# A softmax buffer with the tap outside and the pixel inside, in an eight-core attention and convolution kernel

## The chip, the cores and the metric

The kernel runs on all 8 cores of one Trainium2 chip. Each core takes 4 of the 32 images and the cores don't speak to each other. The time is in device microseconds of the slowest core; the time of the kernel before is the median of 3 runs. A core has a matrix engine (TensorE, PE), a vector engine (VectorE, DVE), an activation engine (ScalarE, ACT), a general one (GpSimd, POOL), and a queue for transfers (SyncE, SP). The working memory SBUF and the accumulation memory PSUM both have 128 partitions; what follows is about the layout inside a partition of SBUF.

## The reference

The input x is 32 images of 56 x 56 pixels and 96 channels, fp32. First a group normalization and outlook attention (12 heads, 3 x 3 window, stride 2), then a group normalization and a depthwise 3 x 3 convolution with the signs of the weights, each added to its input:

```python
v = x @ W_v                                          # x is normalized by groups of 3 channels
v_un = 3x3 patches of v at stride 2                  # 28*28 pixels, 9 taps, 12 heads, 8 channels
x_pool = mean of x over 2x2 pixels                   # 28*28 pixels
a = x_pool @ W_a + b_a                               # 12 heads x 9 queries x 9 taps for each pixel
a = softmax(a * 8 ** -0.5, axis=-1)                  # over the 9 taps
out = einsum('bnpqk,bnpkd->bnpqd', a, v_un)          # weighted sum over the taps, for each query
y = out folded back by adding the 9 queries at their places
x = x + (y @ W_o + b_o)
x = x + depthwise_conv3x3(group_norm(x), sign(w))
```

The softmax over the 9 taps is where the changed buffer is used. An image has 784 pooled pixels, 108 pairs of head and query, and 9 taps.

## The kernel before

An image is worked in two halves: h = 0 has 15 rows of 28 pooled pixels (420), h = 1 has 14 rows (392). The partitions of the softmax buffer `att` are the 108 pairs of query and head (`QN`); inside a partition lie 420 pixels and, for each, 9 taps. There are two such buffers, used by the halves in turn. Each core's fourth image (number 0, `SHARED`) is not worked alone: its heads ride beside the other three images in spare partitions, so that its softmax comes first and its results are stored in memory and read back. The halves come in the order `HALVES`: images 0 and 1 alternate, then 2, then 3.

The softmax of a half goes through these steps, each with a semaphore of its own (`after(...)` waits for the steps named):
- `log`, `logr` (L605, L607): PE multiplies the pooled pixels by the weights of tap k into a PSUM bank; ACT or DVE writes the bank with its bias into `att` at tap k, for all pixels of the half. Nine of them.
- `max` (L1073): DVE reduces a third of the pixels (140 or 112) over the 9 taps into `top`.
- `sub` (L576): POOL or DVE subtracts `top`, repeated over the taps (`over_taps`), from a ninth of the pixels (1 or 2 rows, 28 or 56 pixels; 252 or 504 elements).
- `exp` (L977): ACT, in place, a third at a time. `sum` (L1079): DVE reduces again. `inv` (L1085) and `up` (L982): DVE's reciprocal and ACT's scaling of `top`.
- `mul` (L583): POOL or DVE multiplies a ninth by `top`.
- `high` (L614 on ACT, L616 on DVE): a third is rounded to f16 into `parts[0]`, whose layout has the tap outside and the pixel inside. `low` (L592): POOL or DVE writes what is left of a ninth into `parts[1]`, also f16.
- `stack` (SP): transfers from `parts` to the operand of the products.

The products of a half (32 of them, `SLOTS` and `BODY`) are three steps: `bcast` (L1220), PE spreads the weights over the channels into PSUM; `product` (L1098), DVE multiplies them by the values; `pre` (L879) on POOL adds the two terms of most products; `add` (L1237), PE multiplies by the output weights and accumulates. Four product buffers and two pairs of banks bind these to each other. The convolution's taps (`tap`, L1127 on DVE; `signed` and `ptap` on ACT and POOL) are put between them.

The order on each engine is written out by hand in five long strings (`SYNC`, `TENSOR`, `SCALAR`, `VECTOR`, `GPSIMD`), and each engine works its list in order. The change leaves all five as they are. In the `VECTOR` list stand 24 `max`, 24 `sum`, 13 `logr`, 5 `high` and 16 `low`; in `SCALAR` 59 `logr`, 24 `exp` and 19 `high`; in `GPSIMD` 61 `sub`, 64 `mul` and 56 `low`.

At the end the two buffers serve the last image's convolution: `tail_p` and `tail_sums` are flat views over the first elements of each.

## Time and profile before

| | |
|---|---|
| median of 3 runs | 519.38 us (517.85 to 523.87) |
| the profiled execution | 520.39 us, of which the span of its slowest core, from the first to the last instruction, is 518.6 us |
| spans of the 8 cores | 511.7 to 518.6 us |
| busy of the span | PE 86%, DVE 86%, POOL 73%, ACT 60% |
| mean granted clock of PE, slowest core | 0.904 |
| transfers | 34.51 MB, mean 67 GB/s |

A busy share is the time in which an engine had an instruction in work, over the span. A row of the groups gives the line of the kernel, the engine, the operation, what it writes and reads, its size as partitions x elements, how many there are, their busy time in all with the mean of one in ns, and the idle time before them with what ended it. PEclk is the clock that PE was granted, as a share of the full one.

### The profile page before, as it was taken

Reading aid. Unit: us, or ns where it says so; the run is one execution under the profiler, and the core shown is the slowest. Engines: PE = TensorE matmul, PEld = TensorE weight load, DVE = VectorE, ACT = ScalarE, POOL = GpSimd, SP = SyncE. Lnnn points to the kernel's source line nnn. Section 1 sums busy time; section 2 is a strip of 40 time slices with the busy share of each in tenths; the row PEclk is TensorE's granted clock in tenths of the full one; section 3 lists DMA queues with packets and bytes.
Section 4 is the critical chain, followed back from the end, with each engine's and each line's share of the span. In section 5 each row is a group of like instructions: output and inputs, shape, how many; then the busy total and the mean of one; then the engine's idle time right before and its main releaser. Section 6 shows DMA issues by size and latency. Waiting matters only on the chain. (4 is left out here: it accounts for less than half of the span.)

```text
span 518.6 us, 5741 instructions; the slowest of 8 cores (511.7 to 518.6 us)
## 1 busy us (share of the span) xinstructions
PE 445.9 (86%) x1584; PEld 231.4 (45%) x1584; DVE 446.0 (86%) x540; ACT 310.1 (60%) x423; POOL 379.5 (73%) x412
## 2 busy tenths in 40 slices
PE   5865668699979977998999889989999789998993
PEld 3722223235535433554445445545556334455552
DVE  3149687779978979999979999999999599999896
ACT  5798986874556450549896197534895320067872
POOL 5158666858887779899999999963899576722670
PEclk9995755759979979999999999999999799997997
DMA  7410241451830530044301530333105400020113
GB/s 182 123 28 0 73 143 36 127 145 31 124 57 14 116 65 22 17 110 118 75 4 37 119 98 3 83 94 67 37 0 134 90 5 6 4 61 28 37 57 94
DMA packets 24536, 34.51 MB, mean 67 GB/s; under 512 B 3624, under 2 KB 23024, under 8 KB 24368
## 3 DMA queue, kind: packets, MB, share of 16 engines
q1 hardware_dynamic: 24504, 34.14, 27.7%
q8 instruction: 13, 0.21, 0.2%
q14 instruction: 19, 0.16, 0.1%
HBM read 12.54 MB, written 10.29 MB: 44 GB/s over the span
## 5 line engine op out<-in xcount | busy, mean ns | idle before, releaser
L1237 PE MATMUL acc<-prod,wo 128*128 128x392 f32 x514 | 196.4, 504 | 7.5 <-POOL prod L879 3.6
L1098 DVE TENSOR_TENSOR prod<-bc,VAL 128x784 f32<-128x784 f32 x192 | 179.4, 962 | 18.9 <-PE bc L1220 14.7
L879 POOL TENSOR_TENSOR prod<-prod 128x392 f32<-128x392 f32 x127 | 132.0, 1053 | 43.7 <-DVE prod L1098 43.3
L1237 PEld LDWEIGHTS acc<-prod,wo 128*128 128x128 f32 x514 | 93.6, 192 | 68.6 <-POOL prod L879 16.2
L1220 PE MATMUL bc<-stack,sel 128*128 128x392 f16 x432 | 103.1, 347 | 13.5 <-DVE prod L1098 9.8
L592 POOL TENSOR_TENSOR part<-att,part 108x504 f16<-108x504 f32 (+1 forms) x56 | 67.9, 1226 | 13.8 <-ACT part L614 9.5
L1220 PEld LDWEIGHTS bc<-stack,sel 128*128 128x128 f16 x432 | 39.5, 100 | 84.0 <-DVE prod L1098 33.9
L583 POOL TENSOR_TENSOR att<-att,top 108x504 f32<-108x504 f32 (+1 forms) x64 | 58.7, 936 | 13.0 <-ACT top L982 12.8
L1127 DVE SCALAR_TENSOR_TENSOR strip<-XP,taps,strip 96x448 f32<-96x448 f32 x98 | 66.2, 676 | 0.4
L1196 PE MATMUL side<-pooled,wa 96*108 96x392 f32 (+1 forms) x108 | 57.1, 648 | 7.9 <-ACT att L605 3.0
L576 POOL TENSOR_TENSOR att<-att,top 108x504 f32<-108x504 f32 (+1 forms) x61 | 58.3, 975 | 3.5 <-DVE top L1073 3.0
L605 ACT ACTIVATE att<-side,ba 108x392 f32<-108x392 f32 (+1 forms) x46 | 43.9, 983 | 27.0 <-PE side L1196 26.4
L994 ACT ACTIVATE XN<-acc 32x392 f32<-32x392 f32 x24 | 11.7, 489 | 66.6 <-PE acc L1237 66.3
L614 ACT ACTIVATE part<-att 108x1260 f16<-108x1260 f32 (+1 forms) x19 | 45.2, 2395 | 2.4 <-POOL att L583 2.4
L886 POOL TENSOR_TENSOR X<-X,signed 96x448 f32<-96x448 f32 x32 | 36.3, 1136 | 13.4 <-ACT signed L1015 11.9
L1204 PE MATMUL side<-XN,wv 96*96 96x392 f32 (+1 forms) x64 | 32.8, 622 | 8.0 <-ACT VAL L614 3.9
L1073 DVE TENSOR_REDUCE top<-att 108x140 f32<-108x1260 f32 (+1 forms) x24 | 33.5, 1410 | 5.0 <-ACT att L605 5.0
L977 ACT ACTIVATE att<-att 108x1260 f32<-108x1260 f32 (+1 forms) x24 | 28.9, 1210 | 11.6 <-POOL att L576 11.1
L1196 PEld LDWEIGHTS side<-pooled,wa 96*108 96x108 f32 x108 | 21.5, 215 | 32.0 <-ACT att L605 10.1
L1079 DVE TENSOR_REDUCE top<-att 108x140 f32<-108x1260 f32 (+1 forms) x24 | 33.6, 1405 | 1.9 <-ACT att L977 1.9
L1170 PE MATMUL side<-idn,tok_in 112*96 112x112 f32 x140 | 21.2, 293 | 10.5 <-DMA tok_in<-in_x 6.0
L928 ACT ACTIVATE X<-side 96x448 f32<-96x448 f32 x21 | 19.5, 980 | 10.8 <-PE side L1170 10.6
(112 smaller groups left out, 554.6 us busy)
## 6 DMA issues: line engine op xcount, KB each, us to landing
tok_in<-in_x SPq DMA_DIRECT2D x35, 168.0 KB, 3.9
stack<-part SPq DMA_DIRECT2D x18, 275.3 KB
out<-tok_out SPq DMA_DIRECT2D x28, 168.0 KB, 2.1
stack<-part SPq DMA_DIRECT2D x18, 256.9 KB
part_stash<-part SPq DMA_DIRECT2D x6, 275.3 KB
stack<-part_stash SPq DMA_DIRECT2D x18, 91.8 KB
part_stash<-part SPq DMA_DIRECT2D x6, 256.9 KB
stack<-part_stash SPq DMA_DIRECT2D x18, 85.6 KB
```

The lines of the kernel that those rows point to most:

```text
L576: ins.tensor_tensor(att[b][:, c, :], att[b][:, c, :], over_taps(top[b][:, c]), ALU.subtract).then_inc(done(engine, step), 1)
L583: ins.tensor_tensor(att[b][:, c, :], att[b][:, c, :], over_taps(top[b][:, c]), ALU.mult).then_inc(done(engine, step), 1)
L592: ins.tensor_tensor(low, a4(i, h)[:, :, r], high, ALU.subtract).then_inc(done(engine, step), 1)
L605: ins = nc.scalar.activation(to, source, ACT.Identity, scale=1.0 if scale is None else scale, bias=bias)
L614: ins = nc.scalar.activation(to, source, ACT.Identity)
L879: nc.gpsimd.tensor_tensor(p[:, 0, :], p[:, 0, :], p[:, 1, :], ALU.add).then_inc(done("gpsimd", ("pre",)), 1)
L886: nc.gpsimd.tensor_tensor(y, y, signed[:, pool_taps.index((i, part, n)) % 2, :, :], ALU.add).then_inc(done("gpsimd", ("ptap",)), 1)
L1098: nc.vector.tensor_tensor(prod[:, slot_no(i, g) % PRODUCTS, :, :].rearrange("c a (i j) -> c a i j", j=WIN), b, v, ALU.mult).then_inc(done( ...
L1127: nc.vector.scalar_tensor_tensor(home(i)[:, rows_of_strip(part), :] if last else y, around(i, part, t), sg[:, t:t + 1], y, ALU.mult, ALU.a ...
L1196: nc.tensor.matmul(bank[0:QN, 0:ROWS[h] * WIN], wa[:, k, :, :], pooled[:, 0:ROWS[h], :], start=True, stop=True).then_inc(done("tensor", (" ...
L1220: last = nc.tensor.matmul(banks(i, g)[0:LANES, a, 0:UNIT], sel[:, which, :], stack[h][:, qi, ki * TAPS + kj, si:si + HALF, sj:sj + WIN], s ...
L1237: last = nc.tensor.matmul(acc[0:LANES, 0:UNIT], wo[:, :], prod[:, slot_no(i, g) % PRODUCTS, a, :], start=first, stop=s == LAST[c] and a == ...
```

## The change

The buffer's free dimensions are exchanged: `att` is `[108, 9, 420]` in place of `[108, 420, 9]`, so that the element of pixel n and tap k lies at 420 k + n (before: 9 n + k). Every view of it is rewritten for this: the slices, the four-dimensional view `a4`, the repeated operand `over_taps` (the step of 0 with count 9 moves from the innermost place to the one behind the partitions), and the input of the two reductions, which is turned so that the tap is still the innermost dimension that is read. The flat views for the last image cover the same bytes. Instructions, their number, their order, engines, waits and transfers are as before.

```diff
--- before.py
+++ after.py
@@ -306,12 +306,12 @@
 
         pc = sb("pc", [CH, PIXN[0], WIN])
         pooled = sb("pooled", [CH, ROWS[0], WIN])
-        att = [sb(f"att{b}", [QN, ROWS[0] * WIN, KK]) for b in range(2)]
+        att = [sb(f"att{b}", [QN, KK, ROWS[0] * WIN]) for b in range(2)]
         top = [sb(f"top{b}", [QN, ROWS[0] * WIN]) for b in range(2)]
 
-        tail_p = att[0][0:CH, :, :].rearrange("c n k -> c (n k)")[:, 0:PAD_P * PAD_P].rearrange(
+        tail_p = att[0][0:CH, :, :].rearrange("c k n -> c (k n)")[:, 0:PAD_P * PAD_P].rearrange(
             "c (h w) -> c h w", w=PAD_P)
-        tail_sums = att[1][0:CH, :, :].rearrange("c n k -> c (n k)")[:, 0:2 * 4 * UNIT].rearrange(
+        tail_sums = att[1][0:CH, :, :].rearrange("c k n -> c (k n)")[:, 0:2 * 4 * UNIT].rearrange(
             "c (n u) -> c n u", u=UNIT)
         parts = [sb(f"part{p}", [QN, KK, ROWS[0], GRID], F16) for p in range(PARTS)]
         stack_n = TAPS * KK * (HALF + 1) * GRID
@@ -526,7 +526,7 @@
             return home(i).rearrange("c h w -> c (h w)").rearrange("c (k p t) -> c k t p", k=STRIPS, t=NEAR)
 
         def a4(i, h):
-            return att[buffer(i, h)][:, :, :].rearrange("r (i j) k -> r k i j", j=WIN)
+            return att[buffer(i, h)][:, :, :].rearrange("r k (i j) -> r k i j", j=WIN)
 
         def rows_of(h, n, many=1):
             return slice(ROW_CUTS[h][n * many], ROW_CUTS[h][(n + 1) * many])
@@ -539,7 +539,7 @@
             return range(n * NINTHS // THIRDS, (n + 1) * NINTHS // THIRDS)
 
         def over_taps(t):
-            return bass.AP(t.tensor, t.offset, [*t.ap, [0, KK]])
+            return bass.AP(t.tensor, t.offset, [t.ap[0], [0, KK], *t.ap[1:]])
 
         def rows_of_strip(part):
             return slice(STRIP * part, STRIP * (part + 1))
@@ -573,14 +573,14 @@
             _, i, h, k = step
             after(eng, ("max", i, h, k // THIRDS))
             c, b = columns_of(h, k), buffer(i, h)
-            ins.tensor_tensor(att[b][:, c, :], att[b][:, c, :], over_taps(top[b][:, c]),
+            ins.tensor_tensor(att[b][:, :, c], att[b][:, :, c], over_taps(top[b][:, c]),
                               ALU.subtract).then_inc(done(engine, step), 1)
 
         def times_inverse(eng, ins, engine, step):
             _, i, h, k = step
             after(eng, ("up", i, h, k // THIRDS))
             c, b = columns_of(h, k), buffer(i, h)
-            ins.tensor_tensor(att[b][:, c, :], att[b][:, c, :], over_taps(top[b][:, c]),
+            ins.tensor_tensor(att[b][:, :, c], att[b][:, :, c], over_taps(top[b][:, c]),
                               ALU.mult).then_inc(done(engine, step), 1)
 
         def second_part(eng, ins, engine, step):
@@ -638,7 +638,7 @@
 
             after(eng, *each("low", *half_before(i, h, 2), n=NINTHS))
             bank = bank_of(eng, "log", i, h, k)
-            scaled(engine, step, att[buffer(i, h)][:, 0:ROWS[h] * WIN, k], bank[0:QN, 0:ROWS[h] * WIN], None,
+            scaled(engine, step, att[buffer(i, h)][:, k, 0:ROWS[h] * WIN], bank[0:QN, 0:ROWS[h] * WIN], None,
                    ba[:, k:k + 1])
 
         def values(eng, engine, step):
@@ -973,7 +973,7 @@
 
             def exponential(i, h, n):
                 after(act, *(("sub", i, h, k) for k in ninths_of(n)))
-                a = att[buffer(i, h)][:, columns_of(h, n, THIRDS), :]
+                a = att[buffer(i, h)][:, :, columns_of(h, n, THIRDS)]
                 nc.scalar.activation(a, a, ACT.Exp, scale=SCALE).then_inc(done("scalar", ("exp",)), 1)
 
             def scaled_up(i, h, n):
@@ -1070,13 +1070,13 @@
 
                 after(dve, *each("logr", i, h, n=KK), *each("mul", *half_before(i, h, 2), n=NINTHS))
                 c, b = columns_of(h, n, THIRDS), buffer(i, h)
-                nc.vector.tensor_reduce(top[b][:, c], att[b][:, c, :], AX.X,
+                nc.vector.tensor_reduce(top[b][:, c], att[b][:, :, c].rearrange("r k n -> r n k"), AX.X,
                                         ALU.max).then_inc(done("vector", ("max",)), 1)
 
             def total(i, h, n):
                 after(dve, ("exp", i, h, n))
                 c, b = columns_of(h, n, THIRDS), buffer(i, h)
-                nc.vector.tensor_reduce(top[b][:, c], att[b][:, c, :], AX.X,
+                nc.vector.tensor_reduce(top[b][:, c], att[b][:, :, c].rearrange("r k n -> r n k"), AX.X,
                                         ALU.add).then_inc(done("vector", ("sum",)), 1)
 
             def inverse(i, h, n):
```

## Rows read from the trace of the kernel before

**Rows 1.** page of the slowest core: busy time, and the clock line in 40 slices.
```profile
PE 445.9 (86%) x1584; PEld 231.4 (45%) x1584; DVE 446.0 (86%) x540; ACT 310.1 (60%) x423; POOL 379.5 (73%) x412
...
PEclk9995755759979979999999999999999799997997
```

**Rows 2.** busy time by stage; columns: start:end, length, engines, PEclk, DMA share, GB/s.
```profile
30.00:112.00 82.00, 55.31 (x103) 20.45 (x102) 63.31 (x63) 66.89 (x77) 57.57 (x57) 0.63 0.27 75
...
112.00:400.00 288.00, 267.28 (x1003) 142.47 (x1001) 270.22 (x311) 171.97 (x221) 249.29 (x265) 0.97 0.30 65
...
400.00:519.00 119.00, 102.15 (x373) 52.03 (x371) 105.45 (x157) 50.78 (x85) 61.67 (x68) 0.91 0.17 46
```

**Rows 3.** waits of DVE from 112 to 400 us: total, times, longest.
```profile
DVE prod L1098 <- PE bc L1220: 10.0, 8, 2.0
...
DVE prod L1098 <- PE acc L1237: 3.6, 5, 2.3
```

**Rows 4.** groups of instructions by form; two rows from 112 to 400 us, one from 30 to 112.
```profile
L1073 DVE TENSOR_REDUCE top<-att 108x140 f32<-108x1260 f32 x12 | 17.3, 1452 | 0.0
...
L1073 DVE TENSOR_REDUCE top<-att 108x112 f32<-108x1008 f32 x3 | 3.6, 1191 | 0.0
...
L1073 DVE TENSOR_REDUCE top<-att 108x140 f32<-108x1260 f32 x8 | 11.4, 1454 | 5.0 <-ACT att L605 5.0
```

**Rows 5.** timeline of DVE, five single instructions; columns: start, us, instruction.
```profile
131.32 0.96 DVE L592 TENSOR_TENSOR part<-att,part 108x504 f16<-108x504 f32 x1
...
92.49 0.60 DVE L592 TENSOR_TENSOR part<-att,part 108x252 f16<-108x252 f32 x1 [1.13 <-ACT part L614]
...
71.45 0.61 DVE L576 TENSOR_TENSOR att<-att,top 108x504 f32<-108x504 f32 x1
...
72.31 0.42 DVE L583 TENSOR_TENSOR att<-att,top 108x252 f32<-108x252 f32 x1 [0.24 <-ACT top L982]
...
199.58 1.51 DVE L616 CAST part<-att 108x1260 f16<-108x1260 f32 x1
```

**Rows 6.** groups by form, 30 to 112 us; the fourth row is of the whole run.
```profile
L605 ACT ACTIVATE att<-side,ba 108x392 f32<-108x392 f32 x10 | 9.3, 951 | 6.1 <-PE side L1196 6.1
...
L614 ACT ACTIVATE VAL<-side 96x392 f32<-96x392 f32 x5 | 2.5, 491 | 2.7 <-PE side L1204 2.7
...
L614 ACT ACTIVATE part<-att 108x1260 f16<-108x1260 f32 x6 | 14.7, 2454 | 1.0 <-POOL att L583 1.0
...
L977 ACT ACTIVATE att<-att 108x1260 f32<-108x1260 f32 x20 | 24.8, 1246 | 11.6 <-POOL att L576 11.1 <-DVE att L576 0.5
...
L607 DVE TENSOR_SCALAR att<-side,ba 108x392 f32<-108x392 f32 x6 | 5.5, 917 | 5.8 <-PE side L1196 3.5 <-POOL part L592 2.3
...
L616 DVE COPY VAL<-side 96x392 f32<-96x392 f32 x2 | 1.1, 543 | 0.8 <-PE side L1204 0.8
```

**Rows 7.** groups by form on DVE, 112 to 400 us.
```profile
L616 DVE CAST part<-att 108x1260 f16<-108x1260 f32 x5 | 10.2, 2048 | 0.0
...
L592 DVE TENSOR_TENSOR part<-att,part 108x504 f16<-108x504 f32 x6 | 8.0, 1341 | 0.0
```

**Rows 8.** timeline of POOL; the third row is six instructions.
```profile
159.59 1.41 POOL L592 TENSOR_TENSOR part<-att,part 108x504 f16<-108x504 f32 x1
...
201.75 0.80 POOL L592 TENSOR_TENSOR part<-att,part 108x252 f16<-108x252 f32 x1
...
177.69 6.14 POOL L576 TENSOR_TENSOR att<-att,top 108x504 f32<-108x504 f32 x6
...
186.88 0.62 POOL L576 TENSOR_TENSOR att<-att,top 108x252 f32<-108x252 f32 x1
```

**Rows 9.** timeline of DVE at the start of the last half's products.
```profile
408.96 0.97 DVE L1098 TENSOR_TENSOR prod<-bc,VAL 128x784 f32<-128x784 f32 x1 [4.66 <-PE bc L1220]
```

**Rows 10.** busy time in two stretches of 20 us, columns as in rows 2.
```profile
180.00:200.00 20.00, 15.31 (x51) 7.09 (x50) 17.11 (x18) 8.55 (x9) 16.75 (x19) 0.83 0.35 67
...
300.00:320.00 20.00, 18.61 (x75) 9.99 (x74) 20.00 (x26) 17.84 (x22) 19.57 (x21) 1.00 0.22 60
```

## The prediction, made before the changed kernel ran

> **What bounds the kernel now.** I read the busy line and the clock line first, then the table by stage, then the waits of the busiest engine. VectorE (DVE) and TensorE (PE) are each busy 86% of the span, ScalarE (ACT) 60%, GpSimd (POOL) 73% [rows 1]. That is an average over three stages [rows 2]. From 30 to 112 us the softmax of the first image and a half runs with no products beside it: DVE is busy 63.3 of 82 us, ACT 66.9, POOL 57.6, and the engines hand small pieces to each other. From 112 to 400 us the products run and the softmax halves lie between them: DVE 270.2 of 288 us (94%), PE 267.3 (93%), ACT only 172.0. After 400 us no instruction of the softmax is left. In the middle stage DVE waits 17.8 us in all; 10.0 are for PE's broadcasts and 3.6 for PE's accumulation [rows 3]; it waits almost nowhere for ACT or POOL. So in the middle stage time added to DVE is on the path, and time taken from ACT is not. In the first stage every engine has a share.
>
> **The change part by part.** The buffer's element for pixel n and tap k moves from position 9n + k to 420k + n. Nothing is added, removed or reordered, no DMA reads the buffer in the softmax, and the views laid over it for the last image cover the same bytes. What changes is the step in bytes between consecutive elements, for five kinds of instruction.
>
> *The two reductions over taps (max, sum)*, 48 of them on DVE, read nine neighbours before and nine elements 1,680 bytes apart after. Now 140 pixels take 1.45 us and 112 pixels 1.19 [rows 4], so 0.26 us for 252 elements, 1.04 ns each: one element per cycle, dense. No DVE read at 1,680 bytes is in the trace. The nearest are reads of this buffer at 36 bytes [rows 5]. The second part (504 elements, one input at 36 bytes) takes 0.96 us where a dense subtraction of 504 takes 0.61, so 0.35 us or 0.7 ns an element more; the short form gives the same (0.60 against 0.42 us for 252). The cast to f16 takes 1.51 us undisturbed for 1,260 elements. From above, the DVE evacuation, which writes at 36 bytes, takes 917 ns against 543 for a dense one of 392 columns [rows 6], 0.95 ns an element more, or about one more cycle. So a reduction of 140 pixels costs 0.88 us more (0.7 x 1,260) to 1.31 us (one more cycle each). I take 1.10, half way, since the low row has two inputs and the high one is a write; 0.88 for the 112-pixel form. Below nothing too can't be excluded (third rival). Each row of [rows 4] has a twin of the same count for the sum, so 112 to 400 us has 24 long and 6 short ones, and 30 to 112 us has 16 long and 2 short (a second half has one short third, and there are four second halves): +31.7 us and +19.4 us of DVE.
>
> The Trainium skill, SBUF — State Buffer, section "Door 1: The DMA port swizzle", says that consecutive accesses should stay in one 16-byte line, which lets an fp32 access step four elements for free. It speaks against this change: the reductions leave that bound and everything else comes inside it. [...]
>
> *Evacuations of the logits* (59 on ACT, 13 on DVE) write at 36 bytes now and densely after. ACT: 951 ns for 392 columns against 491 ns for a dense evacuation of as many [rows 6], -0.46 us each. DVE: 917 to 543, -0.37 us each; 11 of the 13 stand before 112 us in the order written out.
>
> *First part (cast to f16)* reads at 36 bytes now. ACT: 2.45 us against 1.25 for the dense exponential of the same 1,260 elements [rows 6], -1.2 us for each of the 19 (15 long). DVE: five, all in the middle stage, mean 2,048 ns [rows 7], 1.51 undisturbed. That is 1.2 ns an element, less than the second part's 1.9 in spite of the same step, so it moves two at a time; dense it would take half of 1.04 ns x 1,260 and the 0.14 us of fixed time in a reduction's 1.45, about 0.8, and I take -0.65 each, between 0 (it stays) and -0.7.
>
> *Second part (subtraction)*: DVE -0.35 us per long and -0.18 per short form, 8 in each stage (6 long in the middle one [rows 7], 5 in the first). POOL takes 1.41 us for 504 and 0.80 for 252, where its dense subtractions take 1.02 and 0.62 [rows 8], so -0.39 and -0.18.
>
> *Less-max, times-inverse, exponential*: their buffer runs become 56 or 28 (140 for the exponential) elements long and the broadcast operand moves its step of zero outward. I cost it at nothing. Bounds: POOL's 0.62 for 252 and 1.02 for 504 are 1.6 ns an element with one operand repeated; if a moving operand costs there, up to the +0.39 that separates the second part from it. It would lie on POOL, 249.3 of 288 us busy [rows 2], and the second part gives back about as much.
>
> **Sum.** Middle stage on DVE: +31.7, casts -3.3, second parts -2.5, evacuations -0.7: **+25.2 us**. DVE's waits for PE cover some: the 4.66 us before the product at 408.96 us [rows 9] is the wait for the last softmax half to be stacked, whose ACT and POOL pieces get shorter by 1.2 and 0.39 us each; I give back 3. So +22. First stage: DVE +19.4 - 4.1 - 2.3 = +13, which raises it from 63.3 to 76 of 82 us, while ACT loses 20 x 0.46 (the ten of [rows 6] and ten of 420 columns) + 7 x 1.2 = 17.6 us. Along the chain of one half the six reductions add 6.6 us and evacuations and first parts give back about 6. Between 0 and +13 I take +4. Total +26 on the profiled execution's 520.4 us: **546 us** (it stands 1 us above the median of the runs shown, 519.4, which rounding hides).
>
> Ends: 0.88 per reduction and all 13.6 us of DVE's waits for PE absorbed gives 25.3 - 6.5 - 13.6 = +5, with +0 in the first stage: 525. 1.31 per reduction with nothing absorbed gives 37.7 - 6.5 = +31 and +17: 568.
>
> **Rivals.** *PE's clock goes with it* (0.13). Where PE is busy 18.6 of 20 us the granted clock is 1.00, where it is busy 15.3 it is 0.83 [rows 10], a third of that time at the lower level, 1.2 GHz. A middle stage stretched from 288 to 310 us lowers PE's mean from 18.6 to 17.2 in 20 us. If half of the 14 windows fall to 0.83, each loses 6.7 us x 1/2 = 3.3 us of PE's work, of which PE's idle covers a third: 7 x 2.2 = +15, so 561. For it: such windows exist. Against: most of the stage has 1.00, with waits in it.
>
> *DVE's added time finds cover* (0.10): the low end above, with waits for PE taking it up: 520 to 531, 526 in the middle. Against it: those waits are short and scattered, and the reductions stand between products, not in the waits.
>
> *The reductions stay at one element per cycle* (0.13), and the kernel is faster. Then DVE has only gains: -6.5 us in the middle stage, and -6.4 in the first, with ACT -17.6 beside it, of which I count -7 on the path: 520.4 - 13.5 = 507. It decides at 0.36 us per reduction (28.8 in long ones in the middle stage, and half of the first stage's 17.6: 37.6 r = 13.5). For it: the second part costs less than a full cycle more at 36 bytes, and only the innermost read steps. Against: every instruction of the trace that leaves the dense step pays at least 0.7 ns an element, twice that break-even.
> The Trainium skill, VectorE: DVE Perf Modes, section "Mode 1× (REGULAR) — the baseline", says that this mode assumes nothing of strides and gives one result per cycle, and that a reduction has no other mode. Read to the letter it gives this rival; the 0.96 us of the second part speaks against that reading, as a tensor_tensor of fp32 would be in the same mode.
>
> **Numbers.** The main case has 0.60 and its own range is 525 to 568; 0.04 is left for what I don't see. The bound for telling a difference is 1%, 5 us. Slower by over 1%: 0.60 + 0.13 + 0.06 of the covered case = 0.79. Within: 0.08. Faster: 0.13. The range leaves out the faster case and the tails: 522 to 568.
>
> **What would show it.** The max and sum rows for 140 pixels should read about 2.55 us (2.33 to 2.76); 1.45 is the third rival. ACT's evacuations should read 0.49 and its first parts 1.25 us, POOL's second parts 1.02, DVE's cast 0.85 undisturbed. DVE's busy time should rise by about 38 us to 484, ACT's fall by 50. The middle stage should be some 22 us longer, and the time after the last softmax half unchanged at about 110 us. PE's clock by stage tells the first rival. A price of the strided reduction outside 0.88 to 1.31 us, or a less-max that slows on POOL, would make the prediction wrong.

## The result, and the profile after

The changed kernel takes 544.24 us in the median of 4 runs (542.76 to 547.32), the kernel before 519.75 beside it: 1.047 times as long, 95% interval 1.039 to 1.055. Predicted were 546 us, in 522 to 568. Executions in a slower state, into which any kernel falls now and then (546.44 us in one experiment whose others took 509 to 513, with a granted clock of 0.79 on four of the eight cores in place of 0.91), are left out of all times and ratios below.

The page of the changed kernel, span, busy line and clock line:

```profile
span 542.7 us, 5741 instructions; the slowest of 8 cores (533.2 to 542.7 us)
...
PE 450.0 (83%) x1584; PEld 232.3 (43%) x1584; DVE 478.9 (88%) x540; ACT 270.9 (50%) x423; POOL 382.6 (71%) x412
...
PEclk9985756779979978999999999988999999997997
```

Against [rows 1], DVE gained 32.9 us of busy time (446.0 to 478.9) and ACT lost 39.2 (310.1 to 270.9); POOL stands where it stood, 382.6 against 379.5, though the prediction had its less-max and times-inverse as unchanged and its second part as cheaper.

Busy time by stage; the middle stage is cut where it ends now (columns as in [rows 2]):

```profile
30.00:112.00 82.00, 51.10 (x103) 19.88 (x101) 70.86 (x63) 53.88 (x77) 57.08 (x54) 0.67 0.26 72
...
112.00:425.00 313.00, 275.20 (x986) 143.79 (x987) 292.05 (x307) 145.31 (x220) 249.97 (x264) 0.94 0.27 60
...
425.00:543.00 118.00, 102.89 (x390) 52.49 (x388) 108.97 (x162) 51.79 (x87) 64.56 (x71) 0.94 0.18 48
```

DVE is busy 292.1 of 313 us (93%), ACT 145.3. PE is busy 275.2 us of the stage, 267.3 before [rows 2], with about the same number of instructions (986 against 1,003): its granted clock is 0.94 of full in the mean of this stage, 0.97 before. The stages are cut more exactly by two landmarks. First the first and last start of the products and of the second parts on POOL in the kernel before (min, median and max duration in ns, first to last start in us):

```profile
L1098 DVE TENSOR_TENSOR prod<-bc,VAL x192: 907/962/991, 112.8 to 458.0; 128x784 f32<-128x784 f32 x192
...
L592 POOL TENSOR_TENSOR part<-att,part x56: 784/1402/2225, 49.8 to 393.8; 108x504 f16<-108x504 f32 x33, 108x252 f16<-108x252 f32 x23
```

and in the changed kernel:

```profile
L1098 DVE TENSOR_TENSOR prod<-bc,VAL x192: 899/964/986, 114.9 to 480.9; 128x784 f32<-128x784 f32 x192
...
L592 POOL TENSOR_TENSOR part<-att,part x56: 642/1112/1556, 52.6 to 422.0; 108x504 f16<-108x504 f32 x33, 108x252 f16<-108x252 f32 x23
```

The first product starts 2.1 us later (112.8 to 114.9). From there to the last second part 281.0 us became 307.1, +26.1. From there to the end of the span 124.8 us became 120.7, -4.1: the wait of 4.66 us before the last half's products [rows 9] is gone (from 405 to 450 us DVE waits nowhere for a broadcast). That the transfers now have longer until DVE is there is a likely reason, and isn't shown. Together +24.1 us.

Groups by form of the changed kernel, of the whole run, those that were to move:

```profile
L1073 DVE TENSOR_REDUCE top<-att 108x140 f32<-108x1260 f32 x20 | 48.2, 2425 | 3.9 <-ACT att L605 3.9
...
L1073 DVE TENSOR_REDUCE top<-att 108x112 f32<-108x1008 f32 x4 | 7.9, 1971 | 0.0
...
L605 ACT ACTIVATE att<-side,ba 108x392 f32<-108x392 f32 x29 | 16.6, 582 | 18.5 <-PE side L1196 18.0 <-POOL part L592 0.3
...
L607 DVE TENSOR_SCALAR att<-side,ba 108x392 f32<-108x392 f32 x7 | 4.3, 608 | 3.7 <-PE side L1196 3.7
...
L614 ACT ACTIVATE part<-att 108x1260 f16<-108x1260 f32 x15 | 18.9, 1260 | 5.1 <-POOL att L583 4.5 <-issue 0.5
...
L616 DVE CAST part<-att 108x1260 f16<-108x1260 f32 x5 | 7.9, 1573 | 0.0
```

The long reductions take 2,425 ns against 1,452 [rows 4], +0.97 us, the short ones 1,971 against 1,191. So 252 elements cost 454 ns, 1.80 ns each in place of 1.04. ACT's evacuations fell from 951 to 582 ns and its first parts from 2,454 to 1,260 [rows 6], DVE's evacuation from 917 to 608, its cast from 2,048 to 1,573 [rows 7].

POOL's groups by form in the changed kernel:

```profile
L583 POOL TENSOR_TENSOR att<-att,top 108x504 f32<-108x504 f32 x37 | 47.6, 1297 | 8.3 <-ACT top L982 8.3
...
L583 POOL TENSOR_TENSOR att<-att,top 108x252 f32<-108x252 f32 x27 | 22.6, 846 | 9.1 <-ACT top L982 9.1
...
L592 POOL TENSOR_TENSOR part<-att,part 108x504 f16<-108x504 f32 x33 | 37.7, 1142 | 5.8 <-ACT part L614 5.0 <-DVE part L616 0.8
```

Times-inverse takes 1,297 and 846 ns, and the second part 1,142. A single long less-max of the changed kernel that nothing disturbs, from POOL's timeline:

```profile
99.17 1.27 POOL L576 TENSOR_TENSOR att<-att,top 108x504 f32<-108x504 f32 x1 [0.63 <-DVE top L1073]
```

It took 1.02 before [rows 8]. I had costed that at nothing.

Waits from 112 to 425 us in the changed kernel (total, times, longest):

```profile
PE bc L1220 <- DVE prod L1098: 20.7, 24, 3.1
...
DVE prod L1098 <- PE bc L1220: 13.9, 13, 2.7
...
POOL att L576 <- DVE top L1073: 13.0, 12, 1.9
```

DVE waits for PE about as before (13.9 us against 10.0 in a somewhat shorter window, [rows 3]). Now PE's broadcasts wait 20.7 us for DVE, and POOL waits 13.0 us for the maxima.

### The profile page after: what moved, and what is told of

Its sections match the earlier page's. It is cut to its first block and busy times, and to the rows that moved or that the text cites. A ratio compares the mean times of both kernels' runs of the same rounds, so it can differ in the third digit from the quotient of the medians.

```text
span 542.7 us, 5741 instructions; the slowest of 8 cores (533.2 to 542.7 us)
## 1 busy us (share of the span) xinstructions
PE 450.0 (83%) x1584; PEld 232.3 (43%) x1584; DVE 478.9 (88%) x540; ACT 270.9 (50%) x423; POOL 382.6 (71%) x412
## 5 line engine op out<-in xcount | busy, mean ns | idle before, releaser
L1237 PE MATMUL acc<-prod,wo 128*128 128x392 f32 x514 | 204.4, 521 | 9.7 <-POOL prod L879 2.6
L1098 DVE TENSOR_TENSOR prod<-bc,VAL 128x784 f32<-128x784 f32 x192 | 179.5, 963 | 19.2 <-PE bc L1220 13.9
L1237 PEld LDWEIGHTS acc<-prod,wo 128*128 128x128 f32 x514 | 97.1, 199 | 75.2 <-POOL prod L879 16.2
L1220 PE MATMUL bc<-stack,sel 128*128 128x392 f16 x432 | 103.4, 346 | 27.9 <-DVE prod L1098 21.6
L583 POOL TENSOR_TENSOR att<-att,top 108x504 f32<-108x504 f32 (+1 forms) x64 | 69.6, 1107 | 17.4 <-ACT top L982 17.3
L1220 PEld LDWEIGHTS bc<-stack,sel 128*128 128x128 f16 x432 | 38.2, 100 | 100.2 <-DVE prod L1098 50.6
L576 POOL TENSOR_TENSOR att<-att,top 108x504 f32<-108x504 f32 (+1 forms) x61 | 65.9, 1095 | 16.6 <-DVE top L1073 16.2
L1196 PE MATMUL side<-pooled,wa 96*108 96x392 f32 (+1 forms) x108 | 54.4, 618 | 11.0 <-DVE att L607 4.4
L1073 DVE TENSOR_REDUCE top<-att 108x140 f32<-108x1260 f32 (+1 forms) x24 | 56.1, 2350 | 3.9 <-ACT att L605 3.9
L592 POOL TENSOR_TENSOR part<-att,part 108x504 f16<-108x504 f32 (+1 forms) x56 | 52.8, 962 | 7.5 <-ACT part L614 5.0
L1079 DVE TENSOR_REDUCE top<-att 108x140 f32<-108x1260 f32 (+1 forms) x24 | 56.2, 2349 | 0.7 <-ACT att L977 0.7
L605 ACT ACTIVATE att<-side,ba 108x392 f32<-108x392 f32 (+1 forms) x46 | 26.8, 592 | 34.8 <-PE side L1196 34.2
L1204 PE MATMUL side<-XN,wv 96*96 96x392 f32 (+1 forms) x64 | 30.5, 580 | 9.4 <-ACT VAL L614 3.8
L614 ACT ACTIVATE part<-att 108x1260 f16<-108x1260 f32 (+1 forms) x19 | 23.1, 1216 | 6.6 <-POOL att L583 5.8
```

The lines of the kernel that those rows point to most:

```text
L576: ins.tensor_tensor(att[b][:, :, c], att[b][:, :, c], over_taps(top[b][:, c]), ALU.subtract).then_inc(done(engine, step), 1)
L583: ins.tensor_tensor(att[b][:, :, c], att[b][:, :, c], over_taps(top[b][:, c]), ALU.mult).then_inc(done(engine, step), 1)
L592: ins.tensor_tensor(low, a4(i, h)[:, :, r], high, ALU.subtract).then_inc(done(engine, step), 1)
L1073: nc.vector.tensor_reduce(top[b][:, c], att[b][:, :, c].rearrange("r k n -> r n k"), AX.X, ALU.max).then_inc(done("vector", ("max",)), 1)
L1079: nc.vector.tensor_reduce(top[b][:, c], att[b][:, :, c].rearrange("r k n -> r n k"), AX.X, ALU.add).then_inc(done("vector", ("sum",)), 1)
L1098: nc.vector.tensor_tensor(prod[:, slot_no(i, g) % PRODUCTS, :, :].rearrange("c a (i j) -> c a i j", j=WIN), b, v, ALU.mult).then_inc(done( ...
```

## The experiments

Ratios are to the kernel before, timed on the same chip, with their 95% interval. The kernel before took 523.65, 522.75 and 523.79 us in the three groups of experiments, and 519.75 beside the changed kernel, so times of different groups are less comparable than ratios; most ranges in us in the expectations stand on 519 to 520. But for the last experiment, these kernels regroup or move values and so leave out the reference's softmax; what is compared is the work of the instructions.

Theory A: the reductions cost more than the whole loss, and the rest of the change gives time back. Its rivals gave part of the loss to POOL, or made the price one of distance and not of lines.

**The reductions alone.** The kernel before with reductions that step 140 elements (112 in the short form):

```diff
-                nc.vector.tensor_reduce(top[b][:, c], att[b][:, c, :], AX.X,
+                nc.vector.tensor_reduce(top[b][:, c], att[b][:, c, :].rearrange("r n k -> r (n k)").rearrange("r (k n) -> r n k", k=KK), AX.X,
```

(The same for the sum.)

> The buffer stays pixel-outside as before; only the two reductions read their 1,260 elements in another order, nine elements 560 bytes apart (448 bytes for the 112-pixel form), so the values are grouped wrongly and the work is the same. Theory A, the price of the changed kernel is the line-by-line reading of its reductions and everything else in it gives some time back: the 140-pixel reductions read 2.43 us as in the changed kernel, DVE's busy time rises by 47 us, and the time is above the changed kernel's 544, at 548 to 556 us. Rival B, the reductions cost less than that on the path and the slower less-max and times-inverse on POOL carry part of the loss: 530 to 540 us. Rival C, the price depends on the size of the step: at 560 bytes another duration than 2.43 us.

Measured: 549.34 us, 1.051 (1.047 to 1.056). The max in its groups by form, and the two landmarks:

```profile
L1073 DVE TENSOR_REDUCE top<-att 108x140 f32<-108x1260 f32 x20 | 47.0, 2365 | 5.0 <-ACT att L605 5.0
...
L1098 DVE TENSOR_TENSOR prod<-bc,VAL x192: 899/961/978, 122.0 to 490.7; 128x784 f32<-128x784 f32 x192
...
L592 POOL TENSOR_TENSOR part<-att,part x56: 789/1400/2206, 53.2 to 429.5; 108x504 f16<-108x504 f32 x33, 108x252 f16<-108x252 f32 x23
```

2,365 ns, 0.06 us less than in the changed kernel, where the step is 1,680 bytes: of rival C there is little. The reductions alone cost 5.1%, as much as the whole change or a little more (the intervals, 1.047 to 1.056 and 1.039 to 1.055, overlap). From the first product to the last second part it takes 307.5 us, and the changed kernel takes 307.1: in the middle stage the reductions are the whole loss. The two differ ahead of it, 122.0 us to the first product against 114.9.

**Everything but the reductions.** The changed kernel with reductions along the pixels, ten elements to an output (fourteen in the short form):

```diff
-                nc.vector.tensor_reduce(top[b][:, c], att[b][:, :, c].rearrange("r k n -> r n k"), AX.X,
+                nc.vector.tensor_reduce(group_out(top[b], c), group_in9(att[b], c), AX.X,
...
+            def group_out(t, c):
+                n, g = c.stop - c.start, group_size(c)
+                return t[:, c.start:c.start + KK * n // g].rearrange("r (k m) -> r k m", k=KK)
+            def group_in9(a, c):
+                g = group_size(c)
+                return a[:, :, c].rearrange("r k (m g) -> r k m g", g=g)
```

> The changed kernel with reductions that read their 1,260 elements along the pixels, ten at a time (fourteen for the short form), 126 outputs in place of 140; the exponential's scale is made tiny so that nothing overflows, and the softmax is not the reference's. Theory A: the reductions read 1.45 us, and the time falls below the kernel before, to 506 to 515 us, since only the gains are left. Rival B (POOL's less-max and times-inverse cost on the path): 518 to 528 us.

Measured: 516.68 us, 0.988 (0.984 to 0.993). Two groups by form:

```profile
L1086 DVE TENSOR_REDUCE top<-att 108x126 f32<-108x1260 f32 x20 | 28.8, 1454 | 3.9 <-ACT att L605 3.9
...
L583 POOL TENSOR_TENSOR att<-att,top 108x504 f32<-108x504 f32 x37 | 47.6, 1298 | 5.0 <-ACT top L982 5.0
```

The reduction is back at 1,454 ns with 126 outputs. The loss has turned into a gain, which settles its sign: the reductions are the loss. But the gain is 1.2%, 6 us, less than the 13 us of the prediction's third rival, and POOL's less-max and times-inverse are still slow (1,298 ns): they may eat a part of the gains. By its ratio (0.988 of 519.4, 513 us) the run lies in theory A's range, by its time between A's and B's. Whether its nearly constant exponential changes the time by its values was not tested.

**What the reduction pays for.** The kernel before, its long reductions reading nine elements at eight steps by turns:

```diff
-                nc.vector.tensor_reduce(top[b][:, c], att[b][:, c, :], AX.X,
...
+                src = att[b][:, c, :].rearrange("r n k -> r (n k)")
...
+                if s == 4:
+                    nc.vector.tensor_reduce(top[b][:, c].rearrange("r (u s) -> r u s", s=4), src.rearrange("r (u k s) -> r u s k", k=KK, s=4), AX.X, ALU.max).then_inc(done_sem, 1)
```

(A branch like this for each s of 1, 2, 4, 5, 10, 20, 35 and 140, and the same for the sum.)

> The kernel before with its 40 long reductions reading their 1,260 elements with nine elements at steps of 4, 8, 16, 20, 40, 80, 140 or 560 bytes by turns (the grouping is wrong but for the first). Theory A, by line: a step that leaves two elements in one 16-byte line is free, so 4 and 8 bytes read 1.45 us and 16 bytes and above all read 2.43. Theory C, by distance: the duration grows with the step, 16 and 20 bytes lying between 1.45 and 2.43. Theory D, a threshold above 16 bytes: 16 bytes still reads 1.45.

One execution, 542.15 us. The groups by form of the maxima, a line for each step; from L1081 to L1095 the steps are 4, 8, 16, 20, 40, 80, 140 and 560 bytes:

```profile
L1081 DVE TENSOR_REDUCE top<-att 108x140 f32<-108x1260 f32 x3 | 4.4, 1458 | 2.8 <-ACT att L605 2.8
...
L1083 DVE TENSOR_REDUCE top<-att 108x140 f32<-108x1260 f32 x3 | 4.4, 1452 | 0.0
...
L1085 DVE TENSOR_REDUCE top<-att 108x140 f32<-108x1260 f32 x3 | 7.3, 2433 | 0.0
...
L1087 DVE TENSOR_REDUCE top<-att 108x140 f32<-108x1260 f32 x3 | 7.2, 2411 | 2.7 <-ACT att L605 2.7
...
L1089 DVE TENSOR_REDUCE top<-att 108x140 f32<-108x1260 f32 x2 | 4.7, 2370 | 0.0
...
L1091 DVE TENSOR_REDUCE top<-att 108x140 f32<-108x1260 f32 x2 | 5.0, 2522 | 0.0
...
L1093 DVE TENSOR_REDUCE top<-att 108x140 f32<-108x1260 f32 x2 | 4.8, 2414 | 0.0
...
L1095 DVE TENSOR_REDUCE top<-att 108x140 f32<-108x1260 f32 x2 | 4.7, 2370 | 0.0
```

There are two prices and nothing between: 1,458 and 1,452 ns at 4 and 8 bytes, 2,370 to 2,522 at 16 bytes and above. Distance does next to nothing and D's threshold above 16 bytes is refuted. Theory A fits: the price is there at every step at which no two consecutive elements share 16 bytes. A plain limit on the step, somewhere between 8 and 16 bytes, fits as well; a step of 12 bytes, which could tell the two apart, was not tried. The Trainium skill, SBUF — State Buffer, section "Door 1: The DMA port swizzle", asks for at least two hits in a 16-byte line, with which this trace agrees (1,452 ns at 8 bytes), and puts the free step of fp32 at four elements; a step of four elements reads 2,433 ns here, and the measurement decides.

**The evacuations alone**, written densely in the kernel before:

```diff
-            scaled(engine, step, att[buffer(i, h)][:, 0:ROWS[h] * WIN, k], bank[0:QN, 0:ROWS[h] * WIN], None,
+            scaled(engine, step, att[buffer(i, h)][:, :, :].rearrange("r n k -> r (n k)")[:, k * ROWS[h] * WIN:(k + 1) * ROWS[h] * WIN], bank[0:QN, 0:ROWS[h] * WIN], None,
```

> The kernel before, but each logit evacuation writes its tap's pixels densely into the buffer (values land at the wrong places, work and regions are the same). ACT's evacuations should fall from 0.96 to 0.58 us and DVE's from 0.92 to 0.61. If ACT's time is on no path after 112 us and only the first stage gains: 515 to 518 us. If evacuations are worth their DVE share and more: 511 to 514. If nothing of it is on the path: 519 to 520 us.

Measured: 521.72 us, 0.997 (0.995 to 0.999), beside 523.65. ACT's busy time fell by 17 us (310.1 to 292.7) for a gain of 0.3%, 1.6 us. Nearly all of it is hidden: what ends most of ACT's idle time ahead of an evacuation is PE's bank (17.1 of 17.4 us for the 392-column form), as in the kernel before.

**Both f16 parts, and each of them alone.**

```diff
+        def a4_dense(i, h, r):
+            n = (r.stop - r.start) * WIN
+            return att[buffer(i, h)][:, r.start * WIN:r.stop * WIN, :].rearrange("r n k -> r (n k)").rearrange(
+                "r (k i j) -> r k i j", k=KK, j=WIN)
...
-            copied(engine, step, parts[0][:, :, r, 0:WIN], a4(i, h)[:, :, r])
+            copied(engine, step, parts[0][:, :, r, 0:WIN], a4_dense(i, h, r))
...
-            ins.tensor_tensor(low, a4(i, h)[:, :, r], high, ALU.subtract)
+            ins.tensor_tensor(low, a4_dense(i, h, r), high, ALU.subtract)
```

> The kernel before, but the first and second f16 parts read their region of the buffer densely (values permuted, regions the same). ACT's first part should fall from 2.49 to 1.26 us, DVE's cast from 2.05 to 1.57 in the mean, POOL's second part from 1.41 to 1.11 undisturbed. If the chain of a half matters in the first stage and at the last half: 512 to 516 us. If only DVE's own 5 us count: 515 to 518. If it is all off the path: 519 to 520 us.

> The kernel before, with only the first f16 part (ACT 19, DVE 5) read densely (values permuted). Together with the second part this gave 12 us. If ACT's 1.2 us and DVE's cast are what counts, through the chain of a half and the port that the cast shares with POOL: -6 to -10 us. If the second part on POOL is what counts: -1 to -4 us.

> The kernel before, with only the second f16 part (POOL 56, DVE 16) read densely (values permuted). If POOL's time is on the path though POOL is busy only 73% of the span: -6 to -10 us. If DVE's own 3 us is all: -2 to -4 us.

Measured: both 509.95 us, 0.976 (0.971 to 0.981); the first part alone 512.09, 0.980 (0.974 to 0.986); the second alone 522.95, 0.999 (0.997 to 1.001). Both together gained more than the best of the three ranges (512 us of 519.4 would be 0.986), and the second part alone less than either of its two. The second part alone, page and group:

```profile
PE 447.1 (86%) x1584; PEld 232.6 (45%) x1584; DVE 439.8 (84%) x540; ACT 309.9 (60%) x423; POOL 363.5 (70%) x412
...
L597 POOL TENSOR_TENSOR part<-att,part 108x504 f16<-108x504 f32 x33 | 37.8, 1144 | 17.8 <-ACT part L619 12.2 <-DMA part_stash<-part 4.3 <-DVE part L621 1.3
```

POOL is 16 us less busy than before (363.5 against 379.5) and DVE 6, and nothing comes of it. The first part alone, two groups and the start of the last half's products:

```profile
L619 ACT ACTIVATE part<-att 108x1260 f16<-108x1260 f32 x15 | 18.9, 1259 | 3.0 <-POOL att L588 2.9
...
L621 DVE CAST part<-att 108x1260 f16<-108x1260 f32 x5 | 7.3, 1456 | 0.0
...
401.06 0.97 DVE L1103 TENSOR_TENSOR prod<-bc,VAL 128x784 f32<-128x784 f32 x1 [0.72 <-PE bc L1225]
```

ACT's first part fell from 2,491 to 1,259 ns and is worth 10 us with DVE's cast. DVE's wait at the last half fell from 4.66 us [rows 9] to 0.72.

DVE's cast is less plain than its mean. Here all five take about 1.46 us. In the changed kernel they spread, from 0.86, which the prediction had for an undisturbed one (0.85), to 2.65:

```profile
148.66 0.86 DVE L616 CAST part<-att 108x1260 f16<-108x1260 f32 x1
...
218.51 2.65 DVE L616 CAST part<-att 108x1260 f16<-108x1260 f32 x1
```

Both read densely, in different orders. Why one form is steady and the other is not was not tested.

**Whose first part?** The same edit on one engine only (`if engine == "scalar"`, or `"vector"`):

> The kernel before, with ACT's 19 first f16 parts alone reading densely, -1.2 us each; DVE's five casts as before. Both together gave -2.0%. If ACT's time is on the path through what waits behind it (the next half's evacuations, the second parts, the stacking): -1.2 to -1.8%. If, as the prediction had it, ACT's time is off the path after 112 us: -0.3 to -0.7%.

> The kernel before, with DVE's five casts alone reading densely, each some 0.6 us shorter; ACT's first parts as before. By DVE's own time: -0.6%. If the cast also frees POOL, which runs long beside it: -0.9 to -1.2%. If the first parts count through ACT: about -0.3%.

Measured: ACT's alone 516.03 us, 0.984 (0.979 to 0.990); DVE's alone 521.38, 0.996 (0.994 to 0.998). Four fifths of the gain come through ACT. In its profiled run, which at 519.94 us is the slowest of its four, the stretch from first to last product shrank by 4.3 us (115.8 to 456.7, against 112.8 to 458.0) and the wait at the last half from 4.66 to 3.29. Where in the run the gain lies is read below, from all eight cores.

**The small operand.** The parts so far add up to 5.1 - 2.0 - 0.1 - 0.3 = +2.7% of 4.7%. Less-max and times-inverse in the kernel before, on the same dense region, with the operand stepping along the pixels:

```diff
-            return bass.AP(t.tensor, t.offset, [*t.ap, [0, KK]])
+            return bass.AP(t.tensor, t.offset, [t.ap[0], [0, KK], *t.ap[1:]])
...
-            ins.tensor_tensor(att[b][:, c, :], att[b][:, c, :], over_taps(top[b][:, c]),
+            ins.tensor_tensor(by_tap(att[b][:, c, :]), by_tap(att[b][:, c, :]), over_taps(top[b][:, c]),
```

(`by_tap` views the region as "r k n".)

> The kernel before, whose less-max and times-inverse read and write the same dense region, but with the small operand stepping along the pixels and repeated over the taps as in the changed kernel (values grouped wrongly). What is left over when the parts of the change tried one by one (reductions +5.1%, first part -2.0%, second part -0.1%, evacuations -0.3%) are taken from the whole (+4.7%) is +2%. Theory M, that is this operand: POOL's long form goes from 1.02 to 1.27 us undisturbed, the short from 0.62 to 0.72, and the time rises by 1 to 2%, 528 to 534 us. Rival N, the duration comes from the steps of the changed buffer in the large operand, not from the small one: durations as before and no change in time. Rival O, the duration rises but POOL is off the path: no change in time.

and the reverse in the changed kernel:

```diff
-            return bass.AP(t.tensor, t.offset, [t.ap[0], [0, KK], *t.ap[1:]])
+            return bass.AP(t.tensor, t.offset, [t.ap[0], [0, KK], [0, t.shape[-1]]])
```

> The changed kernel with the small operand of less-max and times-inverse held at one element per instruction (both steps 0) and the exponential's scale made tiny; the softmax is not the reference's. Theory M: POOL's long form goes back from 1.27 to about 1.02 us and the time falls from 4.7% to about 3% above before. Rival N: it stays at 1.27 us and the time at 4 to 5%.

Measured: the moving operand in the kernel before 529.43 us, 1.010 (1.006 to 1.015); the fixed one in the changed kernel 541.23, 1.031 (1.026 to 1.036). POOL's timeline with the moving operand:

```profile
122.68 1.26 POOL L586 TENSOR_TENSOR att<-att,top 108x504 f32<-108x504 f32 x1 [0.30 <-ACT top L985]
...
129.54 0.72 POOL L586 TENSOR_TENSOR att<-att,top 108x252 f32<-108x252 f32 x1
```

and with the fixed one in the changed kernel:

```profile
121.33 1.02 POOL L583 TENSOR_TENSOR att<-att,top 108x504 f32<-108x504 f32 x1
...
126.81 0.60 POOL L583 TENSOR_TENSOR att<-att,top 108x252 f32<-108x252 f32 x1
```

1.26 and 0.72 us where it runs along the pixels, 1.02 and 0.60 where it stays, in either layout of the buffer: theory M, as to the duration. POOL's busy time differs by 20 us. What that is worth is 1.0%, 5 us, in the kernel before. In the changed kernel it is 1.6% by the ratios (1.047 to 1.031, each uncertain by 0.5% to 0.8%), but by the times themselves 3 us, 0.6% (544.24 to 541.23). What waits for POOL in the kernel before with the moving operand, 112 to 400 us, is PE's weight load for products that POOL has first to add up:

```profile
PEld acc L1240 <- POOL prod L882: 14.4, 22, 2.7
```

It was 8.1 us in the same window of the kernel before. In the changed kernel, which has the moving operand too, it is also 8.1 us (112 to 425 us), so there the slower less-max isn't seen in this wait.

**A layout between the two.** By the sweep a step of 8 bytes costs a reduction nothing, so blocks of two pixels should serve both sides: element (n, k) at 18 (n div 2) + 2 k + n mod 2. The reductions step 8 bytes, and evacuations and f16 parts go in runs of two elements:

```diff
-        att = [sb(f"att{b}", [QN, ROWS[0] * WIN, KK]) for b in range(2)]
+        att = [sb(f"att{b}", [QN, ROWS[0] * WIN // 2, KK, 2]) for b in range(2)]
...
-            return bass.AP(t.tensor, t.offset, [*t.ap, [0, KK]])
+            return bass.AP(t.tensor, t.offset, [t.ap[0], [2, t.shape[-1] // 2], [0, KK], [1, 2]])
...
-            scaled(engine, step, att[buffer(i, h)][:, 0:ROWS[h] * WIN, k], bank[0:QN, 0:ROWS[h] * WIN], None,
+            scaled(engine, step, att[buffer(i, h)][:, 0:ROWS[h] * WIN // 2, k, :], bank[0:QN, 0:ROWS[h] * WIN], None,
...
-                nc.vector.tensor_reduce(top[b][:, c], att[b][:, c, :], AX.X,
+                nc.vector.tensor_reduce(top[b][:, c].rearrange("r (n e) -> r n e", e=2), att[b][:, pair_cols(c), :, :].rearrange("r n k e -> r n e k"), AX.X,
```

> A correct kernel with a third layout: blocks of two pixels, tap, pixel in the block, so that element (n, k) lies at 18 (n div 2) + 2 k + n mod 2. The reductions then step 8 bytes, and the evacuations and the reads of the two f16 parts go in runs of two elements. If two elements per 16-byte line are enough for full speed everywhere, the reductions stay at 1.45 us, ACT's evacuations fall to 0.58, its first part to 1.26 and POOL's second part to 1.1, and the time is 505 to 512 us against 519 to 523 before. If a run of 8 bytes that often straddles two lines is paid as two lines, the parts and evacuations gain half of that: 514 to 518. If the reductions pay at 8 bytes: 530 or more.

Measured: 510.98 us, 0.976 (0.971 to 0.981). It beats both kernels: 12 us less than the one before, and by the ratios (0.976 over 1.047) 7% less than the changed one. Busy line and groups by form:

```profile
PE 443.5 (87%) x1584; PEld 233.3 (46%) x1584; DVE 435.5 (85%) x540; ACT 273.6 (54%) x423; POOL 366.2 (72%) x412
...
L1081 DVE TENSOR_REDUCE top<-att 108x140 f32<-108x1260 f32 x20 | 28.8, 1455 | 5.4 <-ACT att L613 5.4
...
L613 ACT ACTIVATE att<-side,ba 108x392 f32<-108x392 f32 x29 | 17.9, 625 | 19.5 <-PE side L1204 16.9 <-DVE part L600 2.0 <-POOL part L600 0.3
...
L622 ACT ACTIVATE part<-att 108x1260 f16<-108x1260 f32 x15 | 20.2, 1350 | 3.9 <-POOL att L591 3.8
...
L591 POOL TENSOR_TENSOR att<-att,top 108x504 f32<-108x504 f32 x37 | 40.0, 1093 | 5.1 <-ACT top L990 5.1
...
L600 POOL TENSOR_TENSOR part<-att,part 108x504 f16<-108x504 f32 x33 | 41.0, 1244 | 8.0 <-ACT part L622 6.0 <-DMA part_stash<-part 1.2 <-DVE part L624 0.8
```

The reduction reads 1,455 ns as when dense. The evacuations (625 ns) and first parts (1,350) have nearly the whole gain of the dense forms (582 and 1,260), and less-max and times-inverse on POOL keep their price (1,093 ns in the mean, 1,101 before). The middle case of the expectation, a run of 8 bytes that straddles two lines, could hardly occur: with steps of 72 and 8 bytes every run begins at a multiple of 8 bytes, if the buffer does, and then lies within one 16-byte piece.

The small operand moves here with every element too, to and fro between two neighbours, nine times, before it goes on. Two single instructions on POOL:

```profile
114.78 1.05 POOL L591 TENSOR_TENSOR att<-att,top 108x504 f32<-108x504 f32 x1
...
121.27 0.62 POOL L591 TENSOR_TENSOR att<-att,top 108x252 f32<-108x252 f32 x1
```

That is within 0.03 us of the price of an operand that stays. So the dear operand is the one that runs along 28 or 56 pixels before it repeats, and moving as such is not what is paid for; what is paid for was not tested further.

**Where in the run the parts act.** Each profile holds all eight cores. The means over them of the time to the first product, from there to the last second part on POOL, and from there to the end of the span, in us, with DVE's and ACT's busy time in the middle one:

| | first | middle | last | DVE, middle | ACT, middle |
|---|---|---|---|---|---|
| kernel before | 112.7 | 279.9 | 123.0 | 264.2 | 168.5 |
| changed kernel | 114.2 | 304.4 | 119.1 | 287.1 | 141.8 |
| the reductions alone | 122.2 | 304.4 | 121.3 | 289.3 | 168.6 |
| changed, dense reductions | 110.0 | 281.7 | 119.0 | 261.9 | 141.7 |
| changed, fixed operand | 112.6 | 304.4 | 119.3 | 285.3 | 140.9 |
| before, moving operand | 116.3 | 286.2 | 123.3 | 266.1 | 169.0 |
| before, first part dense | 109.9 | 280.0 | 118.9 | 261.4 | 154.8 |
| before, ACT's first part dense | 111.2 | 279.3 | 120.4 | 264.4 | 154.8 |

Each row is one execution, and its cores differ by some us in each stage; in the later groups the kernel before is some 2 us longer on its cores than in its row here (median core 518.4 us against 516.3), in stages that no profile shows. So differences of 2 or 3 us decide nothing. What stands out: the whole loss of the middle stage (24.5 us) is there with the reductions alone, and the 27 us that ACT is less busy in that stage of the changed kernel make it no shorter. What the rest of the change gives back lies ahead of the first product (122.2 to 114.2 us) and in the last stage (121.3 to 119.1). The first part, ACT's and DVE's together, is worth 2.8 us in the first stage and 4.1 in the last, and nothing in the middle. The moving operand costs 6.3 us in the middle stage of the kernel before and nothing in that of the changed one.

## Why the prediction was right, and where its steps were not

- **The bound.** DVE as the engine that sets the middle stage: shown. Time added to its reductions alone made 5.1%, and the middle stage as long as the whole change did (304.4 us in both). That "time taken from ACT is not" on the path there is borne out as well: 27 us less of ACT made no difference to the stage.
- **The reductions.** Half way between 0.88 and 1.31 us I took 1.10; it is 0.97. The low end, the second part's 0.7 ns an element, was the better witness (0.76 measured). For 28.8 + 17.6 long ones this made DVE's added time 6 us too large, 45 for 51, which is why its busy time rose by 33 and not 38.
- **The first parts.** ACT's is worth 8 us by itself, with the cast 10. The sum had it where it is, in the first stage and at the last half, and too small: -4.1 us (core 7 against core 3; 3.9 in the mean of the cores) in place of 3 after the middle stage, and a first stage that grew by about 2 us and not 4. The casts on DVE gave 2.4 us back and not 3.3: only the quickest takes the 0.86 us of an undisturbed one.
- **Less-max and times-inverse.** Costed at nothing, with a bound of 0.39 us that the second part was to give back. This step failed, and the prediction had named it: "a less-max that slows on POOL" was to make it wrong. Measured are 0.25 us on the long and 0.10 on the short form, 1.0% of the time in the kernel before and 0.6 to 1.6% in the changed one. The second part did give POOL its busy time back, and nothing of the time in the kernel before. The total came out near the forecast all the same, because the term is small.
- **The second part and the evacuations.** Small as said, -0.1% and -0.3%. ACT's evacuation fell to 582 ns and not to the 491 of the dense copy that I took for its price; the copy has no bias and 96 partitions in place of 108, and the runs don't tell which of them is the 91 ns. With that ACT's busy time fell by 39 us and not by 50.
- **The stages.** First stage +2.1 us (+4 said), middle +26.1 (+25 said before the 3 given back), last half -4.1 (-3 said).
- **The sum.** +26 said, +24 measured, and partly by luck. In the middle stage the reductions were 3.6 us too dear (28.8 of them at 1.10 and not 0.975 us); with the right price the sum gives +21.6 for DVE there, where the cores' mean is +24.5. The two misses are about equal and cancel.
- **The rivals.** "The reductions stay at one element per cycle": refuted by 2,425 ns. (That a reduction has one mode only stands, in the Trainium skill, VectorE: DVE Perf Modes, in the section "The perf-mode tier table (the rule you actually need)", and not in the one that the prediction names.) "DVE's added time finds cover": not seen; at 0.97 us for a reduction DVE's net in the middle stage is 28.1 - 6.5 = 21.6 us, and the stage grew by 26.1 (24.5 in the mean of the cores). "PE's clock goes with it": the granted clock of the middle stage fell from 0.97 to 0.94, and PE is busy 8 us more. What that can be worth is bounded by DVE's idle time in the stage, which rose by 1.6 us only in the mean of the cores (279.9 - 264.2 to 304.4 - 287.1); whether PE at its old clock would have let DVE find cover is open.

The single parts add up to 5.1 - 2.0 - 0.1 - 0.3 + 1.0 = +3.7%, or to +3.4% with both f16 parts as they were measured together (-2.4), against 4.7 measured (3.9 to 5.5). The reductions take 0.06 us more at 1,680 bytes than at 560, 3 us over 48 of them and so up to 0.5% on this path; the rest is within the intervals. As the table shows, parts that were measured in the kernel before need not be worth the same in the changed one.

## What to carry to other kernels

Choose the order of a buffer by what its busiest engine reads: 16-byte pieces that hold at least two elements read one after the other kept a reduction at full speed here, and blocks of two pixels served the writers and the readers alike. Price a layout on every operand, the small repeated one too. And ask stage by stage whether an engine is on the path: ACT's first parts were worth 8 us in the run, ahead of and behind the stage that DVE sets, and within that stage no difference is seen.

## What the runs showed of the hardware

- A reduction of fp32 on DVE takes about 1,450 ns for 1,260 elements at steps of 4 and 8 bytes (1.04 ns for each further element) and about 2,360 to 2,520 at 16 to 1,680 bytes (1.80 ns at 1,680), with no dependence on the distance beyond a few per cent.
- A write of ACT in runs of 8 bytes is nearly as fast as a dense one: ACT's evacuation 625 ns against 582, with 951 to 962 where each element goes to a place of its own.
- POOL's tensor_tensor in fp32 takes 1.02 us for 504 elements where the small operand repeats one element, nine times or throughout, 1.05 where it goes to and fro between two neighbours, and 1.26 where it runs along 28 or 56 elements before it repeats.
